# Taylor attention and hard-routed trees on one core: statistics by halves, group counts by batch on two engines, ranks and picks inside the attention batches

### What does this kernel compute?

```python
def rms_norm(x, gamma):
    n = jnp.sqrt(jnp.sum(x * x, axis=-1, keepdims=True))
    return gamma * (x / jnp.maximum(n, 1e-12)) * x.shape[-1] ** 0.5

def _L0_attn_ref(x, gamma, w_q, w_kv, w_out):          # HEADS = 8, DIM_HEAD = 16
    ...
    q = second_taylor_expansion(q * dh ** (-0.5))       # [1, x, x x^T * 0.5 ** 0.5]
    k = second_taylor_expansion(k)
    kv_state = jnp.einsum('bhnd,bhne->bhde', k, v)
    k_sum = jnp.sum(k, axis=2)
    den = jnp.einsum('bhnd,bhd->bhn', q, k_sum)
    qk_inv = 1.0 / jnp.maximum(den, EPS)
    out = jnp.einsum('bhnd,bhde->bhne', q, kv_state) * qk_inv[..., None]
    return out.transpose(0, 2, 1, 3).reshape(b, n, h * dh) @ w_out

def _fff(x, nw, nb, w1, b1, w2, b2, act):               # DEPTH = 8, leaves 16 wide
    node = jnp.zeros(x.shape[:2], dtype=jnp.int32)
    for _ in range(DEPTH):
        logit = jnp.einsum('bsd,bsd->bs', x, nw[node]) + nb[node]
        node = 2 * node + 1 + (logit > 0).astype(jnp.int32)
    leaf = node - NN
    h = act(jnp.einsum('bsd,bsdl->bsl', x, w1[leaf]) + b1[leaf])
    return jnp.einsum('bsl,bsld->bsd', h, w2[leaf]) + b2[leaf]

def _L0_ffn_ref(x, ...):
    xn = (x - mu) / jnp.sqrt(sd + 1e-05)
    q, k, v = (_fff(xn, ..., relu) for each of q, k, v)
    att = softmax(q @ k^T / sqrt(D))
    y = xn + att @ v
    return y + _fff(y, f_nw, ..., gelu)

xn = _layernorm(x)
return x + _L0_attn_ref(xn, ...) + _L0_ffn_ref(xn, ...)
```

### What does the change do?

The statistics are taken for the first 16 tiles, then for the other 16, with normalising and one-hot work of the first batches between (ScalarE's square roots likewise). The running counts are kept per batch and no longer per tile: three additions a batch, the first of them over two tiles at once, six batches on GpSimd and the last two on VectorE. What the per-tile count gave to a rank is now given by three more matmuls a batch. The ranks of trees q, k and v are made inside the first Taylor batch and copied to SBUF by ScalarE, in space of the first tree's weights, so that the load of those weights waits for the picks; the picks are made by VectorE two at a time in Taylor batches 1 to 4, from SBUF. Within a batch TensorE puts the first features ahead of the transposes of the sums, and the projection behind the queries; the loop of VectorE is unrolled. Tree f's counts and ranks take the same form.

```diff
+    ranks = weights(0)[0][:, 0:TILES * QKV * GROUPS].rearrange("p (t g) -> p t g", t=TILES)
...
-    def count_earlier(step, oh, pre, batch, engine):
-
-        for t in range(TPB):
-            step(engine.tensor_tensor(pre[:, bass.ds(batch * TPB + t + 1, 1), :], pre[:, bass.ds(batch * TPB + t, 1), :],
-                                      oh[:, bass.ds(batch * TPB + t, 1), :], ALU.add))
+    COUNT_STEPS = 3
+    POOL_COUNTS = BATCH - 2
+
+    def count_batch(step, oh, pre, batch, engine, w):
+
+        half = TPB // 2
+        pairs, both = tile_sums[:, 0:half, 0:w], tile_sums[:, half, 0:w]
+        step(engine.tensor_tensor(pairs, oh[:, bass.ds(batch * TPB, half), :], oh[:, bass.ds(batch * TPB + half, half), :],
+                                  ALU.add))
+        step(engine.tensor_tensor(both, pairs[:, 0, :], pairs[:, 1, :], ALU.add))
+        step(engine.tensor_tensor(pre[:, bass.ds(batch + 1, 1), :].rearrange("p n g -> p (n g)"),
+                                  pre[:, bass.ds(batch, 1), :].rearrange("p n g -> p (n g)"), both, ALU.add))
...
+            sp.wait_ge(s["dest_ready"], BATCH)
             sp.dma_start(w1_v, w1[0], max_dma_last_dim=8192).then_inc(w_in[0], 16)
...
-            count.update(base=count["n"], per=TPB, n=0)
-            with pool.Fori(0, BATCH) as it:
-                count["turn"] = it
-                pool.wait_ge(s["onehot"], it + 1)
-                count_earlier(step, onehot, prefix, it, nc.gpsimd)
-            nc.gpsimd.memset(picked[:, 0, 0:1], 0.0).then_inc(s["prefixed"], 1)
-
-
+            for n in range(POOL_COUNTS):
+                pool.wait_ge(s["onehot"], n + 1)
+                count_batch(step, onehot, prefix, n, nc.gpsimd, QKV * GROUPS)
+            nc.gpsimd.memset(tile_sums[:, 0, 0:1], 0.0).then_inc(s["counted"], 1)
...
+            def count_groups(n):
+                dve.wait_ge(s["onehot"], n + 1)
+                count_batch(step, onehot, prefix, n, V, QKV * GROUPS)
+
+            moments_of(0)
+            variances(0)
+            layer_norm_sums(0)
+            deviations(0)
+            scales(0)
+            dve.wait_ge(s["consts"], CONSTS)
+            dve.wait_ge(s["root_in"], 64)
+            V.tensor_scalar_mul(limit[:, :], limit[:, :], -1.0)
+            V.tensor_copy(turns_bf[:, :], turns_raw[:, :]).then_inc(s["turns_ready"], 1)
+            normalise(0)
+            normalise(1)
+            moments_of(1)
+            variances(1)
             dve.wait_ge(s["turns_ready"], 1)
-            for n in range(BATCH):
+            root_bits(0)
+            layer_norm_sums(1)
+            normalise(2)
+            deviations(1)
+            normalise(3)
+            scales(1)
+            root_bits(1)
+            normalise(4)
+            root_bits(2)
+            normalise(5)
+            root_bits(3)
+            normalise(6)
+            root_bits(4)
+            normalise(7)
+            for n in range(5, BATCH):
...
+            dve.wait_ge(s["counted"], 1)
+            for n in range(POOL_COUNTS, BATCH):
+                count_groups(n)
+            V.memset(picked[:, 0, 0:1], 0.0).then_inc(s["prefixed"], 1)
...
+            def pick(n):
+                dve.wait_ge(two["picked"][n % 2], n // 2 + 1)
+                dve.wait_ge(s["dest_ready"], n)
+                mine = slice(n * TPB, (n + 1) * TPB)
+                step(V.tensor_tensor(picked[:, :, :], ranks[:, mine, :], onehot[:, mine, :], ALU.mult))
+                with nc.allow_low_precision(reason="sums of whole numbers, below 2**24"):
+                    V.tensor_reduce(dest[:, mine, :], picked[:, :, :].rearrange("p t (r g) -> p t r g", r=QKV), AXIS.X,
+                                    ALU.add).then_inc(s["dest_ready"], 1)
+
             place(step, QKV, onehot, dest, "")
-            with dve.Fori(0, BATCH // 2) as it:
-                for b in range(2):
-                    slots_of(step, QKV, onehot, dest, "", it, b)
...
                     over_weights(i - 1)
                 if not last:
                     key_products(dve, V, i + 1)
+                add_constant(i, 0)
+                if 1 <= i <= BATCH // 2:
+                    pick(2 * i - 2)
+                    pick(2 * i - 1)
                 if not first:
                     add_to_x(i - 1)
-                add_constant(i, 0)
                 if not last:
                     query_products(dve, V, i + 1)
                 add_constant(i, 1)
...
+            for i in range(EARLY):
+                taylor(i, first=i == 0, last=i == EARLY - 1)
...
+                    if first and not last and n % 2 == 1 and n < BATCH:
+                        ranks_back(n - 1)
+                        ranks_back(n)
+                    if n == 3:
                         state_back(i)
-                    if n == 5 and not first:
+                    if n == 7 and not first:
                         attn_back(i - 1)
                 if not last:
                     queries_back(i + 1)
...
+            def ranks_back(n):
+                act.wait_ge(two["rank"][n % 2], n // 2 + 1)
+                A.copy(ranks[:, n * TPB:(n + 1) * TPB, :].rearrange("p t g -> p (t g)"), bank(6 + n % 2, TPB * NODES)).then_inc(
+                    two["picked"][n % 2], 1)
...
-                with pe.Fori(0, BATCH // 2) as it:
-                    for b in range(2):
-                        pe.wait_ge(two["picked" + f][b], it)
-
-                        to = bank(6 + b, TPB * w).rearrange("p (t w) -> p t w", w=w)
-                        mine = bass.ds((it * 2 + b) * TPB, TPB)
-                        T.matmul(to, ones_bf[0:1, :], pad_row[0:1, 0:w].unsqueeze(1).broadcast_to([1, TPB, w]), start=True,
-                                 stop=False)
-                        T.matmul(to, before[:, :], oh[:, mine, :], start=False, stop=False)
-                        T.matmul(to, ones_bf[:, :], pre[:, mine, :], start=False, stop=True).then_inc(two["rank" + f][b], 1)
+
+            def rank(trees, oh, pre, f, it, b):
+                w = trees * GROUPS
+                pe.wait_ge(two["picked" + f][b], it)
+
+                to = bank(6 + b, TPB * w).rearrange("p (t w) -> p t w", w=w)
+                mine = bass.ds((it * 2 + b) * TPB, TPB)
+                T.matmul(to, ones_bf[0:1, :], pad_row[0:1, 0:w].unsqueeze(1).broadcast_to([1, TPB, w]), start=True,
+                         stop=False)
+                T.matmul(to, before[:, :], oh[:, mine, :], start=False, stop=False)
+                for apart in range(1, TPB):
+                    T.matmul(to[:, apart:TPB, :], ones_bf[:, :], oh[:, bass.ds((it * 2 + b) * TPB, TPB - apart), :],
+                             start=False, stop=False)
+                T.matmul(to, ones_bf[:, :], pre[:, bass.ds(it * 2 + b, 1), :].broadcast_to([P, TPB, w]), start=False,
+                         stop=True).then_inc(two["rank" + f][b], 1)
...
-                if not first:
-                    sums_back(i - 1)
                 for n in range(2 * CHUNKS):
                     features_t(i, n, last)
-                    if n == 2:
+                    if n == 0 and not first:
+                        sums_back(i - 1)
+                    if first and not last and n % 2 == 1 and n < BATCH:
+                        for b in range(2):
+                            rank(QKV, onehot, prefix, "", n // 2, b)
+                    if n == 3:
                         state_t(i)
                     if n == 5:
-                        if not first:
-                            attn_t(i - 1)
                         sums(i, 0, 0)
                     if n == 6:
                         sums(i, 0, 1)
                     if n == 7 and not first:
-                        project(i - 1)
+                        attn_t(i - 1)
                 if not last:
                     queries(i + 1)
+                if not first:
+                    project(i - 1)
...
-            pe.wait_ge(s["dest_ready"], BATCH)
             taylor(0, first=True)
+            for b in range(2):
+                pe.wait_ge(two["picked"][b], BATCH // 2)
```

More of the change, by code:

```diff
@@ L114, in build @@
     limit = sb("limit", [NODES, 1])
-    oh_cols, pre_cols = TILES * QKV * GROUPS // 2, (TILES + 1) * QKV * GROUPS // 2
+    oh_cols, pre_cols = TILES * QKV * GROUPS // 2, (BATCH + 1) * QKV * GROUPS // 2
     region = sb("sort_then_gather", [P, max(oh_cols + pre_cols, 2 * 2 * SEQ)])
     onehot = region[:, 0:oh_cols].bitcast(BF16).rearrange("p (t g) -> p t g", t=TILES)
-    prefix = region[:, oh_cols:oh_cols + pre_cols].bitcast(BF16).rearrange("p (t g) -> p t g", t=TILES + 1)
+    prefix = region[:, oh_cols:oh_cols + pre_cols].bitcast(BF16).rearrange("p (n g) -> p n g", n=BATCH + 1)
     onehot_f = sb("onehot_f", [P, TILES, GROUPS], BF16)
-    prefix_f = sb("prefix_f", [P, TILES + 1, GROUPS], BF16)
+    prefix_f = sb("prefix_f", [P, BATCH + 1, GROUPS], BF16)
+    tile_sums = sb("tile_sums", [P, TPB // 2 + 1, QKV * GROUPS], BF16)
     dest = sb("dest", [P, TILES, QKV], I32)
@@ L241, in build @@
```

(66 more changed lines are left out.)

6 lines of the change are left out of this document (removed).

### What did one profiled run look like?

The page is one execution under the profiler, slowest core; times in us unless marked ns, Lnnn a source line. Parts: engine busy times, 40 slices in busy tenths (PEclk is TensorE's granted clock), DMA queues, the critical chain, the costliest instruction groups (busy, mean ns, idle before and its releaser), DMA issues.

```text
span 700.3 us, 15258 instructions
## 1 busy us (share of the span) xinstructions
PE 543.8 (78%) x4382; PEld 443.8 (63%) x4382; DVE 407.6 (58%) x1254; ACT 260.9 (37%) x657; POOL 370.8 (53%) x449
## 2 busy tenths in 40 slices
PE   0726788998877699987999997999967770978760
PEld 0411566676765699986999995777746540867650
DVE  6817867777852466664666673576766410556550
ACT  0430355556532245542555454553522120322210
POOL 7257877777702600067744004777445574377773
PEclk9975799999998799999999999999988575899985
DMA  8996155444541955579766553222103633544500
GB/s 269 380 350 207 36 127 119 105 108 107 128 151 19 275 181 138 145 199 320 196 184 171 136 155 90 53 82 81 30 0 111 240 106 114 147 127 131 136 13 0
DMA packets 98899, 99.27 MB, mean 142 GB/s; under 512 B 10101, under 2 KB 83346, under 8 KB 98048
## 3 DMA queue, kind: packets, MB, share of 16 engines
q1 hardware_dynamic: 51696, 46.96, 22.0%
q0 software_dynamic: 13648, 30.32, 14.4%
q10 hardware_dynamic: 33504, 21.27, 12.2%
HBM read 49.85 MB, written 48.58 MB: 141 GB/s over the span
## 4 chain that ended last, share of the span: by engine, by line
PE 52%; DVE 14%; issue 10%; DMA 9%; POOL 7%; ACT 4%; DVEq 1%; POOLq 1%; SPq 0%; ACTq 0%
PE psum L1350 9%; PE psum L1383 8%; DMA rows<-slots 5%; DVE arena L321 5%; PE psum L1332 4%; PE psum L1243 4%; POOL slots_f L517 4%; PE psum L1365 3%; POOL out L524 2%; PE psum L1433 2%; PE psum L1252 2%; PE psum L1226 2%; PE psum L1349 2%; PE psum L1382 2%; PE psum L1449 2%
## 5 line engine op out<-in xcount | busy, mean ns | idle before, releaser
L457 POOL DMA_INDIRECT slots<-token_rows,dest x96 | 105.3, 1097 | 30.4 <-issue 28.9
L1350 PE MATMUL psum<-arena,leaf_place 128*128 x504 | 119.1, 322 | 0.0
L1383 PE MATMUL psum<-arena,leaf_place 128*128 x504 | 113.5, 309 | 0.0
L461 POOL DMA_INDIRECT sort_then_gather<-sorted_out,dest x64 | 60.8, 950 | 74.4 <-DMA sorted_out<-leaf_place 47.4
L1332 PE MATMUL psum<-eye,rows 128*128 128x128 f32 x252 | 71.6, 291 | 30.7 <-DMA rows<-slots_f 18.0
L1350 PEld LDWEIGHTS psum<-arena,leaf_place 128*128 128x128 f32 x504 | 81.4, 203 | 3.7
L524 POOL DMA_INDIRECT out<-leaf_place,arena x63 | 61.7, 980 | 40.4 <-DVE leaf_place L781 23.3
L1383 PEld LDWEIGHTS psum<-arena,leaf_place 128*128 128x128 f32 x504 | 78.6, 197 | 3.9
L321 DVE TENSOR_TENSOR arena<-arena 128x480 f32<-128x480 f32 (+14 forms) x210 | 72.3, 423 | 11.7 <-ACT arena L955 10.9
L1382 PE MATMUL psum<-arena,leafT 72*128 x252 | 56.8, 225 | 20.8 <-issue 18.1
L1365 PE MATMUL psum<-eye,leaf_place 128*128 128x128 f32 x252 | 69.5, 279 | 0.0
(11 more groups left out here) (207 smaller groups left out, 1166.4 us busy)
## 6 DMA issues: line engine op xcount, KB each, us to landing
slots<-arena SPq DMA_DIRECT2D x3, 4032.0 KB, 25.6
rows<-slots SPq DMA_DIRECT2D x63, 192.0 KB
sorted_out<-leaf_place ACTq DMA_DIRECT2D x63, 192.0 KB
slots_f<-unused_row ACTq DMA_DIRECT2D x6, 1349.2 KB
arena<-in_w SPq DMA_DIRECT2D x2, 2176.0 KB, 22.8
arena<-in_w POOLq DMA_DIRECT2D x16, 272.0 KB, 6.7
arena<-in_w SPq DMA_DIRECT2D x2, 2048.0 KB, 10.9
arena<-in_w POOLq DMA_DIRECT2D x16, 256.0 KB, 6.9
```

What stands on the lines that cost most here:

```text
L457: pool.indirect_dma_start(slots[r], bass.IndirectOffsetOnAxis(ap=dest[:, t, r:r + 1], axis=0), xn_all[:, t, :], None).then_inc(scattered[r ...
L461: pool.indirect_dma_start(to, None, sorted_out[r], bass.IndirectOffsetOnAxis(ap=at[:, tile, r % QKV:r % QKV + 1], axis=0)).then_inc(done, 16)
L1350: last = T.matmul(to, rowsT[b][:, t * P:(t + 1) * P], w1_v[:, bass.ds(g * COLS, COLS)], start=False, stop=True)
L1383: last = T.matmul(to, hidT[b][:, t * P:(t + 1) * P], w2_v[:, bass.ds(g * D, D)], start=False, stop=True)
```

### How long did it take before?

| | |
|---|---|
| time, median of 3 runs | 702.59 us (702.52 to 706.15) |
| profiled execution | 701.97 us, span 700.3 us |
| span 0 to 20 us | statistics; TensorE has no work |
| 20.0 to 36.5 us | normalising and one-hot rows: VectorE busy 13.80 us, TensorE 15.06 us |
| 36.5 to 56.0 us | counts: GpSimd busy 11.92 us, TensorE 5.49 us, VectorE 3.96 us |
| 37.3 to 40.1 us | TensorE: keys and queries of batch 0 (L1193, L1199) |
| 56.0 to 68.3 us | ranks and picks: VectorE busy 9.46 us, each matmul of 384 columns for a rank 0.50 us; TensorE's granted clock 0.50 |
| 115.5 to 135.8 us | one Taylor batch: TensorE busy 18.40 us, VectorE 15.50 us, ScalarE 11.33 us; VectorE idle 1.5 us before the query products and 3.1 us before the addition to x; clock 1.00 |
| 222 to 245 us | first trios of leaves: TensorE busy 16.57 us; clock 0.72 |

### What happened to the run time?

New time over old: 0.9592, so faster.

The changed kernel takes 673.83 us (median of 4 runs, 671.99 to 677.46) against 702.56 us before; the ratio is 0.9592 with a 95% interval of 0.9543 to 0.9641. That is 28.7 us less. The profiled execution took 675.34 us, with a span of 673.5 us against 700.3.

A forecast was written before the change was run, and what follows sets the result against it. Bound by a chain of short steps through all engines up to the first attention batch, then by TensorE, with VectorE in the loop. 11 + 1 + 11.5 - 5 + 9 - 1 = 26.5 us off 702.6: about 677 us, range 668 to 687.

The forecast's parts named there:

- The counts kept per batch and shared by two engines: Ahead of the first attention batch: the totals come at about 40 instead of 51 us, 11 us saved.
- The statistics by halves: At the kernel's start: halves start the first transposes earlier, but VectorE was nearly full there; 1 us saved.
- Ranks and picks off the chain: First key products start right after placing, 11.5 us saved; ranks in first batch cost 5 us, picks in four batches 1.
- The order in the batches: In each later attention batch: less waiting between TensorE and VectorE frees 1.5 us a batch, 9 us in six.
- The rival, late scatters that hold up the leaves: At the leaf trees: late scatters and weights behind them cost about 28 us, total about 704 us; no separate chance.

### Why the forecast of 677 us held, and where its terms were off

The forecast was 677 us in a range of 668 to 687; the kernel takes 673.8, against 702.6 before. Its sum was 26.5 us (which gives 676.1), and 28.7 were measured. The main cause of the gain is waiting taken off two chains: the counts and the picks no longer stand ahead of the Taylor batches, whose first products start 18.9 us earlier, and a new order inside these batches shortens those behind the first by 1.5 us or more each. The order is the largest single part: with the old order put back alone the kernel took 686.1 us, a ratio of 0.9811 to the kernel before instead of 0.9592. With the ranks and picks put back alone it took 681.5 us (0.9719), and the new counts alone made the kernel before 1.4% faster (0.9860, interval 0.9813 to 0.9908).

That the sum came so near is partly luck. Up to the first key products it had 23.5 us (11, 1 and 11.5), and 18.9 were measured; from there to the leaves it had 3, and 4.7 were measured; behind the start of the leaves it had nothing, and the profiled executions, whose spans differ by 26.8 us, show 3.2 (3.5 lost in the leaves, 3.4 and 3.3 gained later), of which the runs trace only the part of tree f's counts to the change. The misses have both signs and nearly cancel.

- **The counts kept per batch and shared by two engines, forecast 11 us.** Right for the totals: with the new counts alone the totals came 10.4 us earlier. The first key products came only 8.4 us earlier there, since the ranks, still ahead of them, grew by three matmuls and at the half clock take 1.66 us a batch where a pick took 1.41. In the changed kernel the ranks have moved away, and that loss with them.
- **The statistics by halves, forecast 1 us gained.** Wrong in sign. The step saw that VectorE was nearly full there, but not that the order decides: the second half's statistics stand ahead of the third batch's normalising, and TensorE stood idle for 3.88 us until that normalising was done. With the statistics taken whole again the last one-hot tile came at 39.0 instead of 42.2 us and the key products 3.0 us earlier; in the whole time it could not be told (a ratio of 0.9634 to the kernel before, with an interval that overlaps that of 0.9592).
- **Ranks and picks off the chain, forecast 11.5 less 5 less 1 us.** The ranks moved into the first Taylor batch and the picks into four later ones. With both put back, the first products start 13.4 us later and the stretch from them to the first addition to x is 5.3 us shorter, 7.6 us net at the start of the leaves, 2 more than forecast; the ranks' cost of 5 was right, the 11.5 too small by what the longer ranks would have added there. Up to the first key products the three terms add up: 8.4 and 13.4 less 3.0 for the halves is 18.8 us, and 18.9 were measured. The picks in batches 1 to 4 cost nothing at all: a batch takes 18.80 us with them and without.
- **The order in the batches, forecast 1.5 us a batch, 9 in all.** The first features go ahead of the transposes of the sums, and the projection behind the queries. Without picks 1.5 us is what it is: 20.25 to 18.80 us. With picks in the batch the old order takes 20.80, so here the order is worth 2.0 us in each of the four steps between the first five additions to x, and 12.4 us by the start of the leaves (212.5 instead of 200.1 us). Undone one at a time, the two moves make a batch 19.65 us (transposes first) and 19.80 us (projection ahead of the queries). The step priced the order and the picks apart; they hang together. With the old order the picks delay the products of the queries by 0.55 us; in the new one they run while the queries are made.
- **The last of the seven Taylor batches gained more than the sum gave it.** From the fifth addition to x to the sixth it took 21.3 us before, 17.8 after and 21.5 with the old order put back. The old order makes TensorE wait longer ahead of it, and in each of the three traces with that order its clock fell behind the wait. Of the 3.5 us, 2.1 are TensorE's busy time (17.8 us before, 15.7 after), the rest is waiting. The wait before and after:

```profile
200.64 1.97 PE L1262 MATMUL psum<-eye,leaf_place 128*128 128x128 f32 x8 [3.25 <-DVE leaf_place L707]
```

```profile
178.98 0.66 PE L1306 MATMUL psum<-eye,arena 128*128 128x128 f32 x4 [1.93 <-DVE arena L323]
```

Busy times of the 5 us around the wait, before (198 to 203 us) and after (179 to 184 us):

```profile
198.00:203.00 5.00, 2.36 (x11) 2.36 (x12) 4.78 (x17) 0.00 (x0) 0.00 (x0) 0.77 0.72 274
```

```profile
179.00:184.00 5.00, 4.76 (x40) 4.28 (x41) 3.77 (x9) 2.25 (x4) 3.78 (x5) 1.00 0.60 204
```

The granted clock, the first number behind the five busy times, is 0.77 in one and 1.00 in the other. TensorE had waited 3.2 us before it fell, and 1.9 us where it did not; but with waits of 1.9 and of 2.6 us other kernels show both outcomes (the last part of this document), so how much of this gain is the order's own stays open.

- **Tree f's counts were overlooked.** The chain of waits before has them (VectorE, prefix_f) in every softmax batch; one step fewer took a softmax batch from 11.8 to 11.3 us, with the new counts alone too, and the stage from the first scores to the scatter is 116.8 us instead of 120.2. With the counts alone it is 118.2.
- **The rival, late scatters that hold up the leaves, did not happen.** The scatters ended at 245.5 us, and the trace shows no wait for the weights behind them. The leaves of q, k and v took 206.9 us against 203.4, but that does not follow the scatters: with the scatters early again, over at 185 us, the leaves took 207.7, and with the old order, where the scatters ended at 256, they took 203.4. TensorE's waits for rows of the slots were 11.9 us before, 14.5 in the changed kernel and 14.5 with the scatters early.

What stays open: the 3.5 us more in the leaves, and the 3.3 us gained from the scatter of tree f to the end. The stretch from 594.0 us to the end took 106.3 us before at a granted clock of 0.85, and 102.6 us after at 0.87; with the ranks and picks first 105.6 at 0.82, with the counts alone 101.8 at 0.87, and with only the transposes of the sums put first 103.4 at 0.86. The clock is at most a part of it: TensorE was busy for 68.7 us of the stretch before and for 67.5 after. Nothing of the change that the traces show in that stretch explains the rest.

### What carries over to other kernels?

Small work of an engine that is not the bottleneck costs nothing where it fills that engine's wait for something still being made, and up to its full length where it stands ahead of what the others wait for: here two picks, 2.4 us of VectorE, were free in a batch of one order and made a batch of the other 0.55 us longer. So an order and the work moved into it are to be priced together. And before work is split so that its first half can start early, look at what its second half is put in front of.

### What did the runs show of the hardware?

- Four normalisations of VectorE (128 x 128, one SBUF input) took 1.10 or 1.11 us while GpSimd only issued DMAs or waited, and 1.15 to 1.84 us beside GpSimd's additions in SBUF. The same four at the same time, before and with the new counts alone, where GpSimd's first addition is over two tiles and no longer over one:

```profile
27.72 1.15 DVE L587 TENSOR_SCALAR token_rows<-token_rows,stat_mean,stat_scale 128x128 f32<-128x128 f32 x4
```

```profile
27.72 1.84 DVE L592 TENSOR_SCALAR token_rows<-token_rows,stat_mean,stat_scale 128x128 f32<-128x128 f32 x4
```

The Trainium skill, "SBUF — State Buffer", section "SBUF: two separate sides", says that VectorE and GpSimd share one pair of SBUF ports, which one instruction holds for its whole length while the other engine is blocked, on VectorE's side if it runs in a two-port mode or has two SBUF inputs. The trace agrees that they hold each other up: GpSimd's addition over two tiles took 0.84 and 0.72 us beside the normalising of the changed kernel, and 0.55 us in the last two additions, where no normalising runs. That the normalising runs in such a mode no run here shows. So the counts on GpSimd are not free for VectorE: of the 4.5 us by which the last one-hot tile is late, 1.4 remained when the statistics were taken whole, 0.3 of them from before the normalising.
- The same wait ahead of the last of the seven Taylor batches did not always bring the same clock. With the statistics whole, TensorE did the same work with the same waits as in the changed kernel, and yet the stretch that answers to the one above was granted 0.66, and the batch took 19.1 instead of 17.8 us:

```profile
176.00:181.00 5.00, 5.00 (x30) 4.54 (x30) 3.61 (x9) 2.34 (x4) 3.78 (x5) 0.66 0.56 186
```

With the transposes of the sums put back ahead of the first features it fell after a wait of 2.6 us and stayed low, at 0.71 in the stretch up to the next addition, and the batch took 22.8 us:

```profile
190.00:201.50 11.50, 11.50 (x73) 7.97 (x76) 0.79 (x2) 4.97 (x9) 8.75 (x10) 0.71 0.16 51
```

With only the projection put back TensorE also waited 2.6 us, and the clock stayed at 1.00; the batch took 19.3 us:

```profile
182.00:187.00 5.00, 2.63 (x20) 2.15 (x20) 4.81 (x16) 1.11 (x3) 3.78 (x5) 1.00 1.00 378
```

So after a wait of 1.9 us it stayed or fell, and after one of 2.6 us too. A difference of one or two microseconds behind such a wait is therefore not to be put down to a change by one trace.
